# An attention kernel's hand-written step table: side jobs moved by a few steps, and a clean-up of non-finite values written in another form

## The chip, the cores and the metric

The kernel runs on one core of one Trainium2 chip. The metric is the device time of one execution in microseconds (us), and its median over the runs shown. One execution was recorded by the hardware profiler; every row in this document comes from such a record.

## What is computed

Eight sequences of 64 tokens (512 tokens, width 256) go through two layers, each adding its result to `x` after a layer norm. Layer 0: cross-attention to a context of 1601 positions per sequence, an attention over heads, and a gated choice of one of 8 experts. Layer 1: cross-attention to the same context with biases, a linear recurrence over the 64 tokens, and a mixture of the best 2 of 8 experts with hidden width 1024. Cut to what the change touches:

```
def _L0_xattn_ref(q, k, v, Wq, Wk, Wv, Wo):          # also layer 1, with biases
    scores = einsum('bhqd,bhkd->bhqk', qh, kh) * scale   # 16 heads of 16
    out = einsum('bhqk,bhkd->bhqd', softmax(scores), vh)
    return out_heads_merged @ Wo.T

def _L1_attn_ref(x, A, B, C, gamma, beta):
    ... states of the recurrence s = s @ A.T + u_t ...
    act = gelu(einsum('lbn,dn->bld', states, C))
    norm = (act - mean) / sqrt(var + LN_EPS) * gamma + beta
    return nan_to_num(norm, nan=0.0, posinf=1e6, neginf=-1e6)
```

## The kernel before

The main loop runs over 16 **rounds** `g` (8 sequences in layer 0, then the same 8 in layer 1), and each round over 13 **steps** `k`, one for each 128 positions of the context. What each engine does in a step is written out by hand in `STEP_UNITS`; every engine walks the same list in its own instruction stream, and semaphores join them. The units are:

- `S`: the scores of this step's 128 positions for all heads (TensorE). ScalarE turns them into exponentials. The next step's `S` writes the same memory, so it waits for these.
- `W`: weights times values, from the exponentials of two steps earlier.
- `K0`..`K7` and, for the round after the next, `N0`..`N3`: projections of a quarter of the context to keys. ScalarE copies the result out twice (lines 954, 955), and GpSimd takes the low half (line 559).
- `V0`..`V6`: projections to values. In layer 0 ScalarE copies them out, in layer 1 VectorE (line 1186).
- `P0`..`P15`: scores against the high half of the keys, of which VectorE takes the maximum (line 1199, `mpart`). All `P` units share one place in PSUM, so each waits for the maximum of the one before.
- `T` and `O`: the maxima turned into a row, and the softmax sums spread over the heads.

Keys and values are projected from the context in two halves of 16-bit numbers: `ch` (high, copied by ScalarE in `split_ctx`, line 938) and `cl` (low, subtracted by VectorE, line 1174). In layer 0 each round splits the context of the round after the next in four jobs, one in each step of `CTX_STEPS`. `N0` and `N1` (steps 9 and 10) need the first two jobs; `N2` (step 11) needs all four, by a wait of TensorE on `clo_done`. Each engine does a step's units first, then `split_ctx`, then the step's **events**:

- `stage` (`STAGE_AT`): eight pieces of weights are split into halves, by ScalarE and then VectorE (lines 918 to 926, 1158, 1166). Both wait for the load.
- `power` (`POWERS_AT`): two small matmuls and a copy.
- `FIRST`: the chain from a layer norm to layer 0's queries, `q_stats` to `q_store`, one event a step. `MID`: the chain of layer 0's attention over heads and expert choice, and then layer 1's queries, with `q_make` at offset 23. `SSM`: the chain of the recurrence, with `g_norm` and `g_clean`, and the router. An offset counts steps from step 6 of the round after a pair of sequences is done. The last of the four `SSM` chains runs behind the loop, with nothing beside it.
- `q_store`: six VectorE instructions (lines 1344 to 1347), then three DMAs of SyncE.

VectorE also copies the sums of a round out of PSUM (`take_sums`, line 1226) in step 2 of the next round; `W` of step 3 waits for it. It divides by them in step 4 (behind `O`) and in step 5, each time with a reciprocal and a product (lines 1216, 1219). After the loop, at about 783 us, comes the mixture of experts, which the change doesn't touch.

Of the kernel before, what the change touches and what calls it, by code (L numbers as in the profile page):

```python
# [9 lines left out]
ALU = mybir.AluOpType  # L10
# [6 lines left out]
B = 8  # L17
# [7 lines left out]
S = 1601  # L25
# [15 lines left out]
CLAMP = 1e6  # L41
# [32 lines left out]

SECOND_BANK = ("V3", "V5", "K4", "K5", "K7", "V1", "N1", "N3")
OWN_UNITS = ("V2", "V3", "V4", "V5", "V6")
CTX_STEPS = {3: 0, 5: 1, 7: 2, 9: 3}
PRING = 4


# [2 lines left out]
MID = {0: ["out"], 1: ["a_norm"], 2: ["a_turn"], 3: ["a_v"], 4: ["a_qk"], 5: ["a_e"], 6: ["a_p"], 7: ["a_w"],  # L83
       8: ["a_z"], 9: ["a_x"], 10: ["f_norm"], 13: ["f_turn"], 14: ["f_gate"], 15: ["f_pick"], 16: ["f_0"],
       17: ["f_1"], 18: ["f_2"], 19: ["f_3"], 20: ["f_end"], 21: ["q_norm"], 22: ["q_turn"], 23: ["q_make"],
       27: ["q_store"]}
SSM = {0: ["out"], 1: ["s_norm"], 2: ["s_turn"], 3: ["s_u"], 4: ["s_0"], 5: ["s_1"], 6: ["s_2"], 7: ["s_3"],
       8: ["s_4"], 9: ["s_5"], 10: ["s_y"], 11: ["g_stats"], 12: ["g_norm"], 13: ["g_clean"], 14: ["m_stats"],
       15: ["m_norm"], 16: ["m_turn"], 17: ["r_logits"], 18: ["r_pick"]}
QUERIES = ["q_stats", "q_norm", "q_turn", "q_make", "q_store"]  # L90
FIRST = {(0, 0): 1, (1, 4): 2, (1, 9): 3}
STAGE_JOBS = 8
STAGE_AT = {(0, 2): 1, (0, 6): 2, (0, 8): 3, (0, 10): 4, (0, 12): 5, (1, 1): 6, (1, 10): 7}
POWERS_AT = {(0, 7): 0, (0, 9): 1, (0, 11): 2, (0, 12): 3, (1, 0): 4}
SPLIT_AT = {(G - 1, 9): 0, (G - 1, 11): 1}


# [37 lines left out]
def has_unit(name, g):  # L135

    return name in ("S", "W") or 0 <= round_of(name, g) < G
# [96 lines left out]
def build(nc, d, out):  # L234
    with ExitStack() as ctx:
# [153 lines left out]
        def _(sp):  # L389
# [107 lines left out]
            for g in range(G):  # L497
                for k in range(KT):
                    if k == 1 and g + 1 < G:
                        restack(g + 1, 0)  # L500
                        if g:
                            load_queries(g + 1)
                    if k == 8 and g + 1 < G:
                        restack(g + 1, 1)
                        if g + 2 < G:
                            load_high_queries(g + 2)
                    if k in (4, 6) and g + 2 < B:
                        load_ctx(4 * (g + 2) + k // 2)
                    if k in (8, 10) and g + 3 < B:
                        load_ctx(4 * (g + 3) + k // 2 - 4)  # L510
                    if k in (4, 6) and B <= g + 2 < G:
                        load_parts(g + 2, k // 2 - 2)
                    if k == 12 and g + 2 < B:
                        store_parts(g + 2)
                    for name, layer, t in events(g, k):
                        event(name, layer, t)
                        if name == "stage" and t + 2 < STAGE_JOBS:
                            load_stage(t + 2)
                    if (g, k) == (2, 0):
                        sp.wait_ge(sem("stage_lo"), STAGE_JOBS)  # L520
                        load(aw[:, :, :, :], d["aw"], "aw_in")
                        sp.wait_ge(sem("q_mm"), TT)
                        load(wq[:, :, :], d["wq"][1], "wq1_in")
                    if (g, k) == (B, 8):
                        sp.wait_ge(sem("xo_mm"), TT)
                        load(wo[:, :, :], d["wo"][1], "wo1_in")
                    if (g, k) == (B + 3, 0):
                        sp.wait_ge(sem("f_m"), TT)
                        load(rows[:, 0:2, :], d["rows"][:, 4:6, :], "gamma_in")
                    if (g, k) == (G - 1, 1):  # L530
                        sp.wait_ge(sem("main_mm"), 2 * KT * (G - 1))
                        for w in range(3):
                            load(w32[:, w, :], d["wgu"][w], f"w_in{w}")
# [598 lines left out]
        def _(dve):  # L1132
            chained = [0]

            def link(ins):

                chained[0] += 1
                ins.then_inc(sem("dve_chain"), 1)
                dve.wait_ge(sem("dve_chain"), chained[0])
# [82 lines left out]
            def take_sums(r):  # L1222

                dve.wait_ge(sem("pv_mm"), KT * (r + 1))
                need(dve, "oT_done", 2 * r)
                nc.vector.tensor_copy(osum[:, :, :], pvb).then_inc(sem("o_copied"), 1)
# [41 lines left out]
            def event(name, layer, t):  # L1268
# [65 lines left out]
                elif name in ("f_1", "f_2", "f_3"):  # L1334
                    add_expert_pair(t, int(name[2]) - 1)
                elif name == "f_end":
                    add_expert_pair(t, 3)
                    dve.wait_ge(sem("f_add"), 8 * t + 8)
                    stats(xt)
                elif name == "q_store":  # L1340
                    q = TT * layer + t
                    dve.wait_ge(sem("q32_done"), q + 1)
                    need(dve, "q_out", 48 * q)
                    link(nc.vector.tensor_copy(qh[:, :, :], q32[:, :, :]))
                    link(nc.vector.tensor_tensor(ql[:, :, :], q32[:, :, :], qh[:, :, :], ALU.subtract))
                    for n in range(4):
                        ins = nc.vector.tensor_scalar(qb[:, :, :, n // 2, n % 2, :],
                                                      qh[:, :, :].rearrange("p m (b q) -> p b m q", b=2),
                                                      small[:, SM_HEAD + n:SM_HEAD + n + 1], None, ALU.mult)
                    ins.then_inc(sem("qb_ready"), 1)  # L1350
                elif name in ("s_0", "s_1", "s_2", "s_3", "s_4", "s_5"):
                    i = int(name[2])
                    back = 1 << i
                    dve.wait_ge(sem("scan_mm"), 6 * t + i + 1)
                    nc.vector.tensor_tensor(st_s[:, :, back:NQ], st_s[:, :, back:NQ],
                                            mid[0:N, 0:2 * (NQ - back)].rearrange("n (b q) -> n b q", b=2),
                                            ALU.add).then_inc(sem("scan"), 1)
                elif name == "g_stats":
                    dve.wait_ge(sem("gelu"), t + 1)
                    stats(g_a[:, :])  # L1360
                elif name == "g_norm":
                    link(norm(stats_index(name, layer, t), g_n[:, :], g_a[:, :]))
                    if t == 0:
                        dve.wait_ge(sem("gamma_in"), 16)
                    link(nc.vector.tensor_tensor(g_a[:, :], g_n[:, :], rows[:, 0, :], ALU.mult))
                    link(nc.vector.tensor_tensor(g_n[:, :], g_a[:, :], rows[:, 1, :], ALU.add))
                elif name == "g_clean":
                    link(nc.vector.tensor_scalar(g_f[:, :], g_n[:, :], 0.0, 0.0, ALU.mult, ALU.is_equal))
                    nc.vector.tensor_scalar(g_m[:, :], g_n[:, :], F32_MAX, None, ALU.is_gt)
                    link(nc.vector.tensor_tensor(g_z[:, :], xt, g_n[:, :], ALU.add))  # L1370
                    nc.vector.copy_predicated(xt, g_f[:, :], g_z[:, :])
                    link(nc.vector.scalar_tensor_tensor(g_a[:, :], g_n[:, :], -F32_MAX, g_m[:, :], ALU.is_lt,
                                                        ALU.subtract))
                    link(nc.vector.scalar_tensor_tensor(xt, g_a[:, :], -CLAMP, xt, ALU.mult, ALU.add))
                elif name in ("q_stats", "m_stats"):
                    stats(xt)
                elif name == "r_logits":
                    dve.wait_ge(sem("r_mm"), t + 1)
                    nc.vector.tensor_copy(lgm[:, t:2 * TT:TT, :], mid[:, 0:2 * E].rearrange("p (r e) -> p r e", r=2))\
                      .then_inc(sem("lgm_in"), 1)  # L1380
                    dve.wait_ge(sem("lgm_in"), t + 1)
                    leading_two(slice(t, 2 * TT, TT), t)
                elif name == "r_pick":
                    combine(slice(t, 2 * TT, TT), t)
# [26 lines left out]
            for g in range(G):  # L1411
                for k in range(KT):
                    for name in STEP_UNITS[k]:
                        if name not in ("S", "W") and has_unit(name, g):
                            after_unit(name, round_of(name, g))
                        if k == SUMS_STEP and name == "P2" and g:
                            take_sums(g - 1)
                    if k == DIVIDE_STEP and g:
                        divide(g - 1, 1)
                    if k in CTX_STEPS and g + 2 < B:  # L1420
                        split_ctx(4 * (g + 2) + CTX_STEPS[k])
                    for name, layer, t in events(g, k):
                        event(name, layer, t)
# [127 lines left out]
```

## Time and profile before

| | |
|---|---|
| runs | 1074.62, 1070.47, 1075.81 us; median 1074.62 |
| the profiled execution | 1074.62 us |
| its span, first to last instruction | 1072.8 us |
| mean granted TensorE clock | 0.963 of full |
| rounds 1 to 15, from one `take_sums` to the next | 36 to 50 us each |
| end of the last round to the first expert work | 749 to 783 us |

The span and the profiled execution's own time differ by 1.8 us, which lie outside the instructions. A time like "134.33" below is in us from the start of the span.

### The profile page before, as it was taken

The page shows a single profiled execution, that of the slowest core. Times are in us where ns is not written, and L with a number is a line of the kernel's source. Part 1 is how long each engine was busy: PE and PEld are TensorE (multiplying, and loading weights), DVE is VectorE, ACT ScalarE, POOL GpSimd, SP SyncE. Part 2 cuts the span into 40 slices and gives each one's busy share as a digit, 9 for nine tenths or more (in the row PEclk, how much of TensorE's full clock was granted, in tenths as well). Part 3 has the DMA queues.
Part 4 walks back from the last instruction along what each step waited for, and adds up shares of the span by engine and source line. Part 5 has one row for each costly group of instructions (what it writes and reads, how often), then busy time and mean ns, then how long its engine had stood idle before and what let it go on. Part 6 is the DMA issues. An engine that isn't in the chain of part 4 may idle for free.

```text
span 1072.8 us, 34683 instructions
## 1 busy us (share of the span) xinstructions
PE 961.8 (90%) x15092; PEld 611.9 (57%) x15092; DVE 634.4 (59%) x1055; ACT 554.0 (52%) x1028; POOL 149.2 (14%) x182
## 2 busy tenths in 40 slices
PE   5869889998999999999997998896378999999998
PEld 2436556656656666665664665564255444445887
DVE  5746765667385576666858767755456544356332
ACT  4548776676576666557566556556066221222210
POOL 4302112111111211112112112100000000000000
PEclk9989999999999999999999999997579999999999
DMA  7586376453734343452354434251001322223210
GB/s 269 147 288 209 98 217 157 135 175 80 194 105 144 96 119 97 118 146 69 108 128 114 114 100 117 53 167 45 36 1 40 113 83 90 106 88 109 79 40 21
DMA packets 70461, 123.72 MB, mean 115 GB/s; under 512 B 34420, under 2 KB 45716, under 8 KB 67048
## 3 DMA queue, kind: packets, MB, share of 16 engines
q1 hardware_dynamic: 69480, 119.84, 38.0%
q8 instruction: 121, 1.98, 0.8%
q0 software_dynamic: 544, 1.34, 0.4%
q10 hardware_dynamic: 288, 0.33, 0.1%
q14 instruction: 28, 0.23, 0.1%
HBM read 64.81 MB, written 17.31 MB: 77 GB/s over the span
## 4 chain that ended last, share of the span: by engine, by line
PE 70%; DVE 13%; ACT 8%; issue 4%; DMA 2%; SPq 1%; POOL 0%; ACTq 0%; DVEq 0%
PE ps L607 68%; DVE mpart L1199 4%; ACT p L980 3%; PE ps L858 1%; DMA stage<-in_wkv 1%; DVE rinv L1216 1%; SPq L391 1%; ACT ch L938 1%; DVE cl L1174 1%; ACT kh L955 1%; ACT k L954 1%; DMA c32a<-in_ctxT 1%; PE ps L742 1%; ACT wh L991 1%; DVE wl L1230 0%
## 5 line engine op out<-in xcount | busy, mean ns | idle before, releaser
L1199 DVE TENSOR_REDUCE mpart<-ps 128x2 f32<-128x800 f32 (+1 forms) x256 | 252.6, 988 | 134.6 <-PE ps L607 133.8
L980 ACT ACTIVATE p<-ps 128x512 f32<-128x512 f32 (+1 forms) x416 | 225.5, 595 | 190.4 <-PE ps L607 189.4
L559 POOL TENSOR_TENSOR kl<-k,kh 128x400 f16<-128x400 f32 (+1 forms) x128 | 117.6, 919 | 477.3 <-ACT kh L955 477.3
L607 PE MATMUL ps<-p,v 128*17 128x64 f32 x6656 | 133.9, 224 | 1.0 <-issue 0.5
L1230 DVE SCALAR_TENSOR_TENSOR wl<-w,wh 128x2048 f16<-128x2048 f32 x24 | 55.0, 2292 | 126.3 <-ACT wh L991 126.3
L607 PEld LDWEIGHTS ps<-p,v 128*17 128x17 f32 x6656 | 99.9, 99 | 38.9 <-issue 36.9
L607 PE MATMUL ps<-wvh,ch 128*128 128x256 f16 (+1 forms) x416 | 115.8, 278 | 1.5 <-issue 1.5
L607 PE MATMUL ps<-wvh,cl 128*128 128x256 f16 (+1 forms) x416 | 115.0, 276 | 0.0
L607 PE MATMUL ps<-wvl,ch 128*128 128x256 f16 (+1 forms) x416 | 114.9, 276 | 0.0
L607 PE MATMUL ps<-kh,qbcur 64*128 64x400 f16 (+1 forms) x512 | 87.8, 341 | 29.1 <-DVE mpart L1199 26.2
L607 PEld LDWEIGHTS ps<-qcur,ks 64*128 64x128 f16 (+1 forms) x3328 | 62.2, 97 | 77.1 <-issue 48.6
L607 PE MATMUL ps<-qcur,ks 64*128 64x64 f16 (+1 forms) x3328 | 86.8, 193 | 21.4 <-ACT p L980 18.0
L991 ACT ACTIVATE wh<-w 128x2048 f16<-128x2048 f32 x24 | 45.8, 1910 | 112.6 <-PE ps L607 112.6
L607 PE MATMUL ps<-xch,wh 128*128 128x512 f16 x256 | 97.6, 381 | 0.0
L607 PE MATMUL ps<-xcl,wh 128*128 128x512 f16 x256 | 97.4, 380 | 0.0
L607 PE MATMUL ps<-xch,wl 128*128 128x512 f16 x256 | 97.4, 380 | 0.0
L607 PE MATMUL ps<-ch,wkh 128*128 128x400 f16 (+1 forms) x256 | 89.3, 349 | 6.3 <-ACT kh L955 3.5
L607 PE MATMUL ps<-cl,wkh 128*128 128x400 f16 (+1 forms) x256 | 88.5, 346 | 0.0
L607 PE MATMUL ps<-ch,wkl 128*128 128x400 f16 (+1 forms) x256 | 88.4, 345 | 0.0
L607 PE MATMUL ps<-wh,ih 128*128 128x256 f16 x256 | 69.8, 273 | 0.0
L607 PE MATMUL ps<-wh,il 128*128 128x256 f16 x256 | 69.8, 273 | 0.0
L607 PE MATMUL ps<-wl,ih 128*128 128x256 f16 x256 | 69.8, 273 | 0.0
(204 smaller groups left out, 1388.8 us busy)
## 6 DMA issues: line engine op xcount, KB each, us to landing
ks<-kh SPq DMA_DIRECT2D x256, 100.1 KB
w<-in_wgu SPq DMA_DIRECT2D x16, 1024.0 KB, 4.8
ks<-kl SPq DMA_DIRECT2D x128, 100.1 KB
w<-in_wd SPq DMA_DIRECT2D x8, 1024.0 KB, 4.8
c32a<-in_ctxT SPq DMA_DIRECT2D x16, 400.5 KB, 5.1
cparts<-ch SPq DMA_DIRECT2D x8, 800.5 KB, 7.3
cparts<-cl SPq DMA_DIRECT2D x8, 800.5 KB, 8.7
c32a<-in_ctxT SPq DMA_DIRECT2D x12, 400.0 KB, 3.3
```

The source lines that it names most:

```text
L391: sp.dma_start(dst, src).then_inc(sem(name), 16)
L559: nc.gpsimd.tensor_tensor(kl[:, mt, k0:k0 + w], k32[:, ku % 2, 0:w], kh[:, mt, k0:k0 + w], ALU.subtract).then_inc(sem("klo_done"), 1)
L607: return nc.tensor.matmul(o, lhsT, rhs, start=start, stop=stop, skip_group_check=shared)
L742: last = nc.tensor.transpose(mid[:, P * kc:P * kc + P], src[:, P * kc:P * kc + P], ident[:, :])
L858: last = nc.tensor.transpose(ps[:, 4 + 2 * (i % 2) + kc, P * t:P * t + P], xc[:, i % 2, t, P * kc:P * kc + P], ident[:, :])
L938: nc.scalar.activation(ch[u][:, kc, k0:k0 + w], c32[s][:, 0:w], ACT.Copy).then_inc(sem("chi_done"), 1)
L954: nc.scalar.activation(k32[:, i % 2, 0:w], o[:, 0:w], func, **how).then_inc(sem("k32_done"), 1)
L955: nc.scalar.activation(kh[:, mt, k0:k0 + w], o[:, 0:w], func, **how).then_inc(sem("khi_done"), 1)
L980: nc.scalar.activation(p32[0:n, step % PRING, BANK * side:BANK * side + BANK], ps[0:n, side, :], ACT.Exp, scale=DH ** -0.5).then_inc(sem(" ...
L991: nc.scalar.activation(wh[:, w % 2, :], w32[:, w % 3, :], ACT.Copy, scale=W_SCALE)\
L1199: nc.vector.reduce_max(mpart[:, j0:j0 + 3:2, quarter], o.rearrange("p (b c) -> p b c", b=2)[:, :, 0:w], AX.X).then_inc(sem("max_done"), 1)
L1230: nc.vector.scalar_tensor_tensor(wl[:, w % 2, :], w32[:, w % 3, :], W_SCALE, wh[:, w % 2, :], ALU.mult, ALU.subtract).then_inc(sem("wlo_do ...
```

## The change

The context splits go from steps 3, 5, 7, 9 to steps 4, 6, 8, 10, and their loads one step later as well. `q_store` of layer 1's queries goes from offset 27 to 24, which is from step 7 to step 4 of rounds 4, 6, 8 and 10. The query chains of tiles 2 and 3 start in (1, 0) and (1, 6), where they started in (1, 4) and (1, 9); a pair is (round, step). The stage and power events move. `take_sums` goes, on VectorE, from behind `P2` to the place of `S`: the list of step 2 is `V4 P2 V5 S P3`, so it now comes behind the copy of `V5`. `g_clean` is written with seven linked instructions and a memset where there were six instructions, two of them without a link (`link` makes VectorE wait for the end of the instruction).

```
-CTX_STEPS = {3: 0, 5: 1, 7: 2, 9: 3}
+CTX_STEPS = {4: 0, 6: 1, 8: 2, 10: 3}
...
-       27: ["q_store"]}
+       24: ["q_store"]}
...
-FIRST = {(0, 0): 1, (1, 4): 2, (1, 9): 3}
+FIRST = {(0, 0): 1, (1, 0): 2, (1, 6): 3}
-STAGE_AT = {(0, 2): 1, (0, 6): 2, (0, 8): 3, (0, 10): 4, (0, 12): 5, (1, 1): 6, (1, 10): 7}
-POWERS_AT = {(0, 7): 0, (0, 9): 1, (0, 11): 2, (0, 12): 3, (1, 0): 4}
+STAGE_AT = {(0, 3): 1, (0, 5): 2, (0, 7): 3, (0, 9): 4, (0, 12): 5, (1, 7): 6, (1, 12): 7}
+POWERS_AT = {(0, 6): 0, (0, 8): 1, (0, 10): 2, (0, 11): 3, (1, 5): 4}
...
-                    if k in (4, 6) and g + 2 < B:
+                    if k in (5, 7) and g + 2 < B:
                         load_ctx(4 * (g + 2) + k // 2)
-                    if k in (8, 10) and g + 3 < B:
+                    if k in (9, 11) and g + 3 < B:
                         load_ctx(4 * (g + 3) + k // 2 - 4)
...
                     link(nc.vector.tensor_tensor(g_a[:, :], g_n[:, :], rows[:, 0, :], ALU.mult))
+                    link(nc.vector.memset(g_z[:, :], 0.0))
                     link(nc.vector.tensor_tensor(g_n[:, :], g_a[:, :], rows[:, 1, :], ALU.add))
                 elif name == "g_clean":
                     link(nc.vector.tensor_scalar(g_f[:, :], g_n[:, :], 0.0, 0.0, ALU.mult, ALU.is_equal))
-                    nc.vector.tensor_scalar(g_m[:, :], g_n[:, :], F32_MAX, None, ALU.is_gt)
-                    link(nc.vector.tensor_tensor(g_z[:, :], xt, g_n[:, :], ALU.add))
-                    nc.vector.copy_predicated(xt, g_f[:, :], g_z[:, :])
-                    link(nc.vector.scalar_tensor_tensor(g_a[:, :], g_n[:, :], -F32_MAX, g_m[:, :], ALU.is_lt,
-                                                        ALU.subtract))
-                    link(nc.vector.scalar_tensor_tensor(xt, g_a[:, :], -CLAMP, xt, ALU.mult, ALU.add))
+                    link(nc.vector.copy_predicated(g_z[:, :], g_f[:, :], g_n[:, :]))
+                    link(nc.vector.tensor_scalar(g_m[:, :], g_n[:, :], F32_MAX, CLAMP, ALU.is_gt, ALU.mult))
+                    link(nc.vector.tensor_tensor(g_z[:, :], g_z[:, :], g_m[:, :], ALU.add))
+                    link(nc.vector.tensor_scalar(g_m[:, :], g_n[:, :], -F32_MAX, -CLAMP, ALU.is_lt, ALU.mult))
+                    link(nc.vector.tensor_tensor(g_z[:, :], g_z[:, :], g_m[:, :], ALU.add))
+                    link(nc.vector.tensor_tensor(xt, xt, g_z[:, :], ALU.add))
...
                     for name in STEP_UNITS[k]:
-                        if name not in ("S", "W") and has_unit(name, g):
+                        if name == "S":
+                            if k == SUMS_STEP and g:
+                                take_sums(g - 1)
+                        elif name != "W" and has_unit(name, g):
                             after_unit(name, round_of(name, g))
-                        if k == SUMS_STEP and name == "P2" and g:
-                            take_sums(g - 1)
```

## Rows read from the trace of the kernel before

**Rows 1.** The page, busy time of TensorE and the chain that ended last.

```profile
PE 961.8 (90%) x15092; PEld 611.9 (57%) x15092; DVE 634.4 (59%) x1055; ACT 554.0 (52%) x1028; POOL 149.2 (14%) x182
...
PE 70%; DVE 13%; ACT 8%; issue 4%; DMA 2%; SPq 1%; POOL 0%; ACTq 0%; DVEq 0%
```

**Rows 2.** The waits: who waited for whom, us in total, times, longest.

```profile
PEld ps L607 <- DVE mpart L1199: 38.0, 48, 2.7
```

**Rows 3.** Timeline of round 0: start, duration, instruction, idle before and releaser.

```profile
67.96 0.63 ACT L918 ACTIVATE wkh<-stage 128x512 f16<-128x512 f32 x1 [10.15 <-DMA stage<-in_wkv]
...
70.13 0.61 PE L607 MATMUL ps<-qcur,ks 64*128 64x64 f16 x16 [7.29 <-ACT p L980]
71.39 0.52 PE L607 MATMUL ps<-kh,qbcur 64*128 64x400 f16 x2 [0.65 <-DVE mpart L1199]
...
76.81 0.34 PE L607 MATMUL ps<-kh,qbcur 64*128 64x400 f16 x2
```

**Rows 4.** Timeline of round 1, steps 9 to 11.

```profile
132.13 0.41 PE L607 MATMUL ps<-qcur,ks 64*128 64x64 f16 x16
...
134.33 0.41 PE L607 MATMUL ps<-qcur,ks 64*128 64x64 f16 x16
...
134.84 0.64 PE L607 MATMUL ps<-p,v 128*17 128x64 f32 x32
...
135.29 1.10 DVE L1174 TENSOR_TENSOR cl<-c32a,ch 128x800 f16<-128x800 f32 x1 [1.29 <-ACT ch L938]
...
136.54 0.33 PE L607 MATMUL ps<-ch,wkh 128*128 128x400 f16 x1 [1.06 <-DVE cl L1174]
```

**Rows 5.** Timeline of TensorE, four waits of rounds 1 and 3.

```profile
110.80 0.34 PE L607 MATMUL ps<-kh,qbcur 64*128 64x400 f16 x2 [1.95 <-DVE mpart L1199]
...
140.34 0.45 PE L607 MATMUL ps<-qcur,ks 64*65 64x64 f16 x16 [0.96 <-ACT p L980]
...
141.51 0.51 PE L607 MATMUL ps<-kh,qbcur 64*128 64x400 f16 x2 [0.72 <-DVE mpart L1199]
...
219.43 0.34 PE L607 MATMUL ps<-kh,qbcur 64*128 64x400 f16 x2 [0.59 <-DVE mpart L1199]
```

**Rows 6.** Timeline of round 4, steps 5 and 7.

```profile
253.36 0.34 PE L607 MATMUL ps<-kh,qbcur 64*128 64x400 f16 x2 [0.28 <-DVE mpart L1199]
...
263.47 0.28 DVE L1344 CAST qh<-q 128x256 f16<-128x256 f32 x1
...
264.24 0.87 DVE L1347 TENSOR_SCALAR qb<-qh,small 128x256 f16<-128x256 f16 x4
...
266.40 0.34 PE L607 MATMUL ps<-kh,qbcur 64*128 64x400 f16 x2 [2.45 <-DVE mpart L1199]
```

**Rows 7.** Timeline of round 12, steps 2 and 3.

```profile
601.68 0.41 DVE L1226 COPY osum<-ps 128x256 f32<-128x256 f32 x1
602.01 0.68 DVE L1186 SCALAR_TENSOR_TENSOR v<-ps,rows 128x512 f32<-128x512 f32 x1
...
602.27 1.09 PE L607 MATMUL ps<-p,v 128*17 128x64 f32 x64
```

**Rows 8.** Timeline of VectorE behind the loop, the last `g_clean`.

```profile
773.27 0.29 DVE L1368 TENSOR_SCALAR g_f<-g_n 128x256 uint32<-128x256 f32 x1
...
774.26 0.45 DVE L1371 COPY_PREDICATED x<-g_f,g_z 128x256 f32<-128x256 uint32 x1
...
775.06 0.42 DVE L1374 SCALAR_TENSOR_TENSOR x<-g_a,x 128x256 f32<-128x256 f32 x1
```

**Rows 9.** Instructions by line and form: count, busy us, mean ns, idle before.

```profile
L1410 DVE MEMSET ps<- 128x256 f32 x1 | 0.3, 272 | 0.1
```

**Rows 10.** Busy time by stretch; the number behind POOL's is the granted clock.

```profile
66.00:76.30 10.30, 5.51 (x63) 3.10 (x64) 7.09 (x12) 5.35 (x12) 0.89 (x1) 0.50 0.78 274
...
267.40:270.80 3.40, 3.40 (x34) 1.57 (x37) 0.42 (x2) 0.71 (x2) 0.00 (x0) 0.50 0.66 180
```

## The prediction

> **What bounds the kernel now.** I read the page's busy times first: TensorE is busy for 961.8 of 1072.8 us, and the chain that ended last lies on it for 70%, on VectorE for 13%, on ScalarE for 8% [rows 1]. So the loop is TensorE's instruction stream plus its waits, and a side job costs something only where TensorE ends up waiting for it. Second, the waits: the weight loads of TensorE waited 38.0 us in 48 places for a maximum that VectorE was late with [rows 2]. Third, the timeline around every place that the change moves, to see which of the three engines comes last there. The reader should look in each for the order in which one engine's work stands in its stream, as a moved job is done only when its engine comes to it. Last, the granted clock by stretches [rows 10].
>
> **The context splits, one step later.** Look at round 1. `S` of step 9 ends at 132.54. ScalarE takes the exponentials and the two copies of `N0`, then copies `ch`; VectorE subtracts `cl` until 136.39; `N2` starts at 136.54 [rows 4]. So from the end of that step's `S` to `N2` lie 4.0 us of ScalarE and VectorE in series. TensorE itself was ready at 135.48, when `W` of step 10 ended, and waited 1.06 us [rows 4]. After the change the same series starts at the end of `S` of step 10, 134.74 [rows 4], so `N2` starts at 138.74: 2.2 us later, a wait of 3.3 us. The chain is as long as before, and a whole step of cover (2.2 us) is gone.
>
> - Round 0 has the same picture (a wait of 0.7 us before): +2.2 us.
> - Rounds 2 and 4 run a large matmul event (`a_qk`, 2.0 us) in step 10, which hides part: +1.1 and +1.3 us.
> - Rounds 3 and 5 run `f_1` there (1.7 us), and had no wait: +1.8 us each.
>
> Sum +10.4 us. Bounds: 0, if the 4.0 us shrink because ScalarE has less to do ahead of it, to +13.2 us, which is 2.2 us in each of six rounds.
>
> Something goes away in the same rounds. With the third job out of step 7, VectorE is free for the maximum of `P10`: three waits of `P11`, of 0.88, 0.59 and 0.59 us (rounds 2, 3, 5; one of them in [rows 5]), go, and in round 0 some 0.6 us of small waits behind `N2`. That is -2.6 us. In step 4 the first job stands behind the first division, ahead of the maximum of `P6`, and waits there for ScalarE's copy. `P7` comes about 0.2 us later in rounds 2, 3 and 5, and `f_pick` behind the third job costs some 0.25 us twice: +1.2 us. The loads behind the splits move with them; no wait for a context load stands in the loop, so I cost them at nothing, covered by a distance of three steps to their use.
>
> **The first stage event.** In round 0 ScalarE stood at `stage` 1 for 10.15 us, until the load had landed at 67.96, and with it everything behind it: TensorE waited 7.29 us for exponentials, then 0.65 us for a maximum [rows 3]. One step later the wait still ends at 67.96, as the issue order of the loads ahead of it is the same, but TensorE now has `S`, `P5`, `W` and `V6` to do meanwhile. It doesn't keep that gain: `P7`, at 76.81 [rows 3], needs VectorE's maximum of `P6`. Behind the stage job stand the maximum of `P5`, a split and `q_store`, in the old order and in the new, which gives 76.2. With the small waits behind it I take -1.0 us; bounds 0 and -7.9 us, the whole wait.
>
> **Round 1's events.** The 1-partition stage pieces cost ScalarE 2.1 us and VectorE 1.2 us in series. Piece 6 goes from (1, 1), where it cost 1.95 us [rows 5], to (1, 7), ahead of the same pattern of two `V` and two `P`: 2.05 us. Piece 7 goes from (1, 10), where it cost 0.96 and 0.72 us [rows 5], to (1, 12), with step 0 of round 2 as cover: about 0.55 us. The query chain of tile 2 puts its `q_store` ahead of `P6` of round 1 (+1.5 us), and a wait of 0.83 us for its norm goes. Sum -0.4 us; bounds -3 and +3. The powers are 0.44 us of TensorE wherever they stand.
>
> **`q_store` in step 4.** It costs VectorE 1.64 us, from 263.47 to 265.11 [rows 6]. In step 7 it held up the maximum of `P10`, and `P11` waited 2.45 us [rows 6]; in rounds 6, 8 and 10 the same wait is 0.50, 1.10 and 1.27 us. In step 4 it stands behind the first division and ahead of the maximum of `P6`, for which `P7` already waits (0.28 us, [rows 6]), so all of it is added there. Round 4: with the split's 1.0 us also ahead of `P6`, +2.7 - 2.45 = +0.25. Round 6: +1.7 - 0.5 = +1.2. Rounds 8 and 10: +0.6 and +0.4. Sum +2.4 us. Bounds: -5.3, if it is hidden in step 4, to +5. Its three DMAs are now issued in step 4, ahead of the loads of step 5; SyncE waits for VectorE there, and nothing behind it is due before step 8.
>
> In round 8 the same four `qb` instructions took 1.51 us and not 0.87, with a subtraction of GpSimd beside them. The Trainium skill ("SBUF — State Buffer", Who interferes with whom) says that VectorE and GpSimd share one pair of ports, which one of them holds for a whole instruction. By it `q_store` costs 0.6 us more wherever `kl` runs beside it, and the sum would be +2.4 more; GpSimd has finished `K4`'s part by then.
>
> **`take_sums` behind `V5`.** In layer 1 VectorE copies `V5` out. The copy of the sums ended at 602.09, and `W` of step 3 started at 602.27 [rows 7]. Now `V5`'s copy (0.68) comes first and can start when its matmuls end (601.82), then the sums (0.41): done at 602.87, `W` 0.6 us later. Where an event lies between (rounds 8, 10, 11, 13) it is 0.3 to 0.4 us, in round 9 nothing, in the last 0.3 us. Sum over eight rounds +2.9 us; bounds 0 and +5. In layer 0 the order of VectorE's work is the same as before.
>
> **`g_clean`.** The six instructions took from 773.27 to 775.48, 2.21 us [rows 8]. The seven new ones: three of 0.29 (tensor with scalar), one of 0.45 (the predicated copy) and three of 0.42, with 0.04 us between each pair of linked ones: 2.82 us. The memset is another 0.27 us [rows 9] and a gap. That is +0.9 us for each tile. Behind the loop it is on the path in full. In rounds 11 and 13 it stands ahead of maxima that TensorE waits for (1.42 us), so in full as well; in round 15 no `P` is left, and it is hidden by TensorE's own work. Sum +2.8 us; bounds +0.9 and +4.
>
> **The clock.** After the 2.45 us wait [rows 6] TensorE had the half clock (1.2 GHz) from 267.40 to 270.80; after the long wait of round 0 from 66.00 to 76.30 [rows 10]. Such a short stretch costs half its length, 1.7 us. I expect waits as long as that of [rows 6] in rounds 0, 1, 4, 8 and 10, not each with a stretch behind it, and two stretches of before go (rounds 1 and 4): net one or two more, +2.0 us; bounds -3.4 and +10.
>
> The Trainium skill ("TensorE: Matmul & The Clock Gate", Part 1) says that the half rate is the engine's default and activity lifts it. By that rule every lengthened wait may bring a half-clock stretch; see the second rival.
>
> **Sum**: 10.4 - 2.6 + 1.2 - 1.0 - 0.4 + 2.4 + 2.9 + 2.8 + 2.0 = +17.7 us. The profiled execution took 1074.62 us (span 1072.8), which is also the median. Forecast: 1092 us. A measurement of this kernel can tell about 0.5% (5.4 us) from no change.
>
> **Rivals.**
>
> - *The late `N2` is hidden* (same, or just slower). ScalarE and VectorE, relieved in steps 3, 5, 7 and 9, would come to the last job early enough. For it: both are idle for over 40% [rows 1]. Against: the series starts with the exponentials of the same step, whose `S` TensorE has only just done. Without the 10.4 us and the clock's 2.0: +5.3, 1080 us.
> - *Each longer wait costs a stretch of half clock* (slower still). At nine places (six `N2`, three `P7`) instead of one or two: some +14 us more, 1105 us. For it: the stretches that followed waits before [rows 10]. Against: two waits of 1.7 us in round 11 had none behind them.
> - *The wait for the stage load goes* (faster). The whole 7.9 us and the 2.8 us that the half clock took from 70.7 to 76.3 are saved: -10.7 where I have -1.0. This needs the load landed by about 62 us, where now it is 67.96 [rows 3]. It decides only if the late `N2` is hidden too, as the other terms add 6.3 us: 1070 us. Against: no load ahead of it is moved.
>
> **Chances.** Forecast 0.65, hidden `N2` 0.14, clock 0.14, stage load 0.07. The hidden case, at +5.3 us, lies on the bound of 0.5%, so half of it counts as slower, and 0.06 of the forecast's chance as within the bound: slower 0.59 + 0.14 + 0.07 = 0.80, within 0.5% 0.06 + 0.07 = 0.13, faster 0.07. The range goes from the hidden case to just short of the clock's, 1079 to 1103 us, and leaves out these two ends, the clock's and the stage load's.
>
> **What would show it.** In the changed trace: `N2` waits for `cl` of 2.9 and 3.3 us in rounds 0 and 1, 1.3 to 1.8 in rounds 2 to 5; ScalarE still waits for the stage load to about 68 us; `P7` of rounds 4, 6, 8 and 10 waits 2 to 3 us for `mpart`, and `P11` of the same rounds hardly; `W` in step 3 waits for `osum` in layer 1; from the last `g_norm` to `m_stats` 0.9 us more. I am wrong if `N2` doesn't wait, or if the waits are there and other waits behind them shrink by as much.

## The result

| | before | after |
|---|---|---|
| runs of this comparison, us | 1074.62, 1070.47, 1075.81, 1068.32 | 1097.93, 1103.1, 1099.23, 1100.25 |
| median, us | 1072.55 | 1099.74 |
| ratio after to before | | 1.026, 95% interval 1.0211 to 1.0308 |
| profiled execution, us | 1074.62 | 1102.79 |
| its span, us | 1072.8 | 1100.8 |

The change makes the kernel 2.6% slower, 27 to 28 us. The forecast was 1092 us, +17.7. Direction and range hold; the sum is about 10 us short. The forecast started from 1074.62 us, and the kernel before has a median of 1072.55 us here and of 1070.1 to 1070.8 us in the comparisons below, so differences say more than times.

The page of the kernel after, which answers to [rows 1]:

```profile
PE 970.1 (88%) x15092; PEld 614.2 (56%) x15092; DVE 639.4 (58%) x1063; ACT 554.5 (50%) x1028; POOL 148.8 (14%) x182
...
PE 73%; DVE 13%; ACT 6%; issue 4%; DMA 2%; SPq 1%; POOL 0%; ACTq 0%; DVEq 0%
```

Read it as two parts. TensorE stood idle for 1100.8 - 970.1 = 130.7 us, where it was 1072.8 - 961.8 = 111.0 before: +19.7. The same 15092 matmuls took 8.3 us longer. The forecast had +15.7 for the waits and +2.0 for the clock.

The waits of the kernel after (who waited for whom, us in total, times, longest), of which the first answers to [rows 2]:

```profile
PEld ps L607 <- DVE mpart L1199: 48.9, 36, 6.7
...
PEld ps L607 <- ACT p L980: 17.6, 26, 2.3
PE ps L607 <- DVE cl L1174: 12.3, 7, 3.4
...
PE ps L607 <- DVE oT L1219: 4.3, 2, 2.7
PE ps L607 <- DVE osum L1226: 3.6, 8, 0.7
```

Fewer waits for `mpart` (36, not 48), but longer. Not all of the 10.9 us between 38.0 and 48.9 is new: the longest, 6.7 us, is the wait behind the stage load of round 0, which before was put down to the exponentials. The same row of the kernel before shows it, with a longest wait of 7.7 us:

```profile
PEld ps L607 <- ACT p L980: 27.2, 33, 7.7
```

Six of the seven waits for `cl` are `N2`. Those for `oT` include one that the forecast did not have.

Timeline of the kernel after, TensorE, in order of time (start, duration, instruction, idle before and releaser). In round 0 are the stage event, as in [rows 3], and `N2`; in round 1 the events, as in [rows 5], and `N2`, as in [rows 4]; the last is in round 2:

```profile
70.90 0.51 PE L607 MATMUL ps<-kh,qbcur 64*128 64x400 f16 x2 [6.45 <-DVE mpart L1199]
...
96.61 0.33 PE L607 MATMUL ps<-ch,wkh 128*128 128x400 f16 x1 [3.38 <-DVE cl L1174]
...
123.79 0.34 PE L607 MATMUL ps<-kh,qbcur 64*128 64x400 f16 x2 [2.76 <-DVE mpart L1199]
...
126.42 0.69 PE L607 MATMUL ps<-am 64*64 64x64 f32 x4 [1.61 <-DVE oT L1219]
...
139.11 0.34 PE L607 MATMUL ps<-kh,qbcur 64*128 64x400 f16 x2 [1.76 <-DVE mpart L1199]
...
148.93 0.49 PE L607 MATMUL ps<-ch,wkh 128*128 128x400 f16 x1 [3.25 <-DVE cl L1174]
...
169.41 0.26 PE L607 MATMUL ps<-p,v 128*17 128x64 f32 x1 [2.48 <-issue]
```

The same view of step 5 of round 4, where the wait of step 7 in [rows 6] now stands, and of rounds 8 and 10:

```profile
271.91 0.51 PE L607 MATMUL ps<-kh,qbcur 64*128 64x400 f16 x2 [2.76 <-DVE mpart L1199]
...
457.85 0.34 PE L607 MATMUL ps<-kh,qbcur 64*128 64x400 f16 x2 [2.36 <-DVE mpart L1199]
...
549.37 0.34 PE L607 MATMUL ps<-kh,qbcur 64*128 64x400 f16 x2 [2.35 <-DVE mpart L1199]
```

Round 12, VectorE and TensorE, against [rows 7]. The sums are copied behind `V5`, and `W` waits 0.61 us:

```profile
626.97 0.69 DVE L1186 SCALAR_TENSOR_TENSOR v<-ps,rows 128x512 f32<-128x512 f32 x1
627.58 0.42 DVE L1226 COPY osum<-ps 128x256 f32<-128x256 f32 x1
...
628.05 1.09 PE L607 MATMUL ps<-p,v 128*17 128x64 f32 x64 [0.61 <-DVE osum L1226]
```

Behind the loop, VectorE's `g_clean` and the transpose of `xm` that ends TensorE's wait for this chain, against [rows 8]:

```profile
801.44 0.27 DVE L1366 MEMSET g_z<- 128x256 f32 x1
...
802.20 0.29 DVE L1369 TENSOR_SCALAR g_f<-g_n 128x256 uint32<-128x256 f32 x1
...
804.59 0.42 DVE L1375 TENSOR_TENSOR x<-x,g_z 128x256 f32<-128x256 f32 x1
...
807.10 0.66 PE L742 MATMUL ps<-ident,xm 128*128 128x128 f32 x2 [8.60 <-DVE xm L1150]
```

That last wait was 7.61 us before, so +1.0:

```profile
777.57 0.66 PE L742 MATMUL ps<-ident,xm 128*128 128x128 f32 x2 [7.61 <-DVE xm L1150]
```

The granted clock (the number behind POOL's), against [rows 10]; 1.00 is 2.4 GHz and 0.50 is 1.2 GHz. The first three stretches lie in the waits of rounds 0, 1 and 4, or behind them:

```profile
66.30:79.30 13.00, 7.74 (x90) 3.57 (x94) 7.89 (x14) 7.07 (x14) 1.78 (x2) 0.51 0.71 233
124.40:130.80 6.40, 4.79 (x84) 2.66 (x72) 2.59 (x4) 1.22 (x3) 0.00 (x0) 0.50 0.41 115
271.40:277.40 6.00, 5.49 (x91) 3.00 (x91) 3.56 (x5) 1.24 (x3) 0.69 (x1) 0.50 0.51 137
...
458.50:461.90 3.40, 3.40 (x64) 1.70 (x56) 2.21 (x4) 0.61 (x2) 0.11 (x1) 0.57 0.84 259
549.40:552.80 3.40, 3.40 (x92) 2.17 (x93) 2.99 (x4) 0.96 (x2) 0.72 (x1) 1.00 0.73 198
```

The last two rows are a lesson of their own. The waits ahead of them are alike (2.36 and 2.35 us); behind the first TensorE had nearly the half clock and did 64 matmuls in 3.4 us, behind the second it had the full clock and did 92.

### The profile page after: what moved, and what is told of

The parts are those of the page before. It is cut to its first block, busy times and chain, and to the rows that moved or that the text cites. A ratio compares the mean times of both kernels' runs of the same rounds, so it can differ in the third digit from the quotient of the medians.

```text
span 1100.8 us, 34691 instructions
## 1 busy us (share of the span) xinstructions
PE 970.1 (88%) x15092; PEld 614.2 (56%) x15092; DVE 639.4 (58%) x1063; ACT 554.5 (50%) x1028; POOL 148.8 (14%) x182
## 3 DMA queue, kind: packets, MB, share of 16 engines
q0 software_dynamic: 544, 1.34, 0.3%
## 4 chain that ended last, share of the span: by engine, by line
PE 73%; DVE 13%; ACT 6%; issue 4%; DMA 2%; SPq 1%; POOL 0%; ACTq 0%; DVEq 0%
PE ps L607 71%; DVE mpart L1199 3%; ACT p L980 2%; DVE rinv L1216 2%; DVE cl L1174 2%; PE ps L858 1%; DMA stage<-in_wkv 1%; SPq L391 1%; DMA c32a<-in_ctxT 1%; ACT ch L938 1%; PE ps L742 1%; ACT kh L955 1%; ACT k L954 1%; ACT wh L991 1%; DVE oT L1219 0%
```

## The experiments

**The change in four parts.** Each is put into the kernel before by itself. `c1_splits_only` has the context splits and their loads:

```
-CTX_STEPS = {3: 0, 5: 1, 7: 2, 9: 3}
+CTX_STEPS = {4: 0, 6: 1, 8: 2, 10: 3}
...
-                    if k in (4, 6) and g + 2 < B:
+                    if k in (5, 7) and g + 2 < B:
...
-                    if k in (8, 10) and g + 3 < B:
+                    if k in (9, 11) and g + 3 < B:
```

> The kernel before with the context splits and their loads one step later, and nothing else. Theory 1 (the waits are as worked out, and the clock was sized too small): N2 waits in rounds 0 to 5, about 3 us in rounds 0 and 1 and 1 to 1.5 us in rounds 2 to 5, which is +9 to +10 us in waits, and new half-clock stretches add 2 to 4 us: 1084 to 1088 us. Theory 2 (most of the excess lies in the events of rounds 0 and 1, not in the clock): +8 to +9 us and no more half-clock time than before, 1081 to 1083 us. If the late N2 were absorbed by other waits: within 5 us of before.

Measured: median 1080.11 us, ratio 1.0096 (1.0066 to 1.0127), +10 us. TensorE, `N2` in rounds 0, 1, 2 and 3:

```profile
94.69 0.49 PE L607 MATMUL ps<-ch,wkh 128*128 128x400 f16 x1 [3.25 <-DVE cl L1174]
...
145.79 0.49 PE L607 MATMUL ps<-ch,wkh 128*128 128x400 f16 x1 [1.72 <-DVE cl L1174]
...
190.46 0.33 PE L607 MATMUL ps<-ch,wkh 128*128 128x400 f16 x1 [1.34 <-DVE cl L1174]
...
236.43 0.33 PE L607 MATMUL ps<-ch,wkh 128*128 128x400 f16 x1 [1.07 <-DVE cl L1174]
```

The late `N2` is real, and it is the largest single part. The expectations here were worked out from 1074.6 us, and the kernel before took 1070.1 us beside these runs. As a difference, +10 us lies between theory 2 (+8 to +9 us) and theory 1 (+11 to +14 us), nearer to theory 2; the clock of these runs, further down (+1.1 us), agrees with that.

`c2_qstore_only` has `q_store` in step 4:

```
-       27: ["q_store"]}
+       24: ["q_store"]}
```

> The kernel before with layer 1's q_store in step 4 in place of step 7, and nothing else. Both theories: the wait of P11 in rounds 4, 6, 8, 10 goes (2.45, 0.50, 1.10, 1.27 us) and P7 waits 1.6 us longer in each, net +1 to +1.5 us in waits. Theory 1 adds up to two half-clock stretches (+1.7 us each) for the waits of 2.4 us, less the one of round 4: 1074 to 1078 us. Theory 2: 1074 us.

Measured: 1072.27 us, 1.0011 (0.9989 to 1.0032). The waits of `P7` in rounds 4, 6, 8 and 10 are 1.85, 1.85, 2.37 and 2.36 us; what `P11` waited goes, all but 0.88 us in round 4. The part costs too little to be told from nothing; the expected +1 to +1.5 us of waits is within that.

`c3_round01_only` has the three tables of events:

```
-FIRST = {(0, 0): 1, (1, 4): 2, (1, 9): 3}
+FIRST = {(0, 0): 1, (1, 0): 2, (1, 6): 3}
-STAGE_AT = {(0, 2): 1, (0, 6): 2, (0, 8): 3, (0, 10): 4, (0, 12): 5, (1, 1): 6, (1, 10): 7}
-POWERS_AT = {(0, 7): 0, (0, 9): 1, (0, 11): 2, (0, 12): 3, (1, 0): 4}
+STAGE_AT = {(0, 3): 1, (0, 5): 2, (0, 7): 3, (0, 9): 4, (0, 12): 5, (1, 7): 6, (1, 12): 7}
+POWERS_AT = {(0, 6): 0, (0, 8): 1, (0, 10): 2, (0, 11): 3, (1, 5): 4}
```

> The kernel before with only the stage, power and first-layer query events moved as in the change. Theory 1: waits about 0 to +3 us in rounds 0 and 1, and some half-clock time; 1072 to 1078 us. Theory 2 (the events of rounds 0 and 1 cost the rest by themselves): +6 to +9 us, 1079 to 1082 us. The new wait of power 4 in step 5 of round 1 for the division is there in both, 1 to 1.6 us, as is a wait of P7 of round 1 of 2 us or more.

Measured: 1077.92 us, 1.008 (1.0062 to 1.0098), +8 us, where the forecast had -1.4 for the two terms. TensorE in rounds 1 and 2 of this kernel:

```profile
112.72 0.34 PE L607 MATMUL ps<-kh,qbcur 64*128 64x400 f16 x2 [1.86 <-DVE mpart L1199]
...
115.34 0.69 PE L607 MATMUL ps<-am 64*64 64x64 f32 x4 [1.71 <-DVE oT L1219]
...
129.58 0.51 PE L607 MATMUL ps<-kh,qbcur 64*128 64x400 f16 x2 [3.01 <-DVE mpart L1199]
...
159.01 0.22 PE L607 MATMUL ps<-p,v 128*17 128x64 f32 x1 [2.76 <-issue]
```

As a difference this is what theory 2 expected of the events (+6 to +9 us). There are two waits that the forecast did not see. Power 4 writes the bank `mid` that `O` also uses, so in step 5 it waits until VectorE has divided (`oT`). And three jobs of VectorE meet ahead of one maximum in step 7:

```profile
125.14 1.03 DVE L1174 TENSOR_TENSOR cl<-c32a,ch 128x800 f16<-128x800 f32 x1 [1.55 <-ACT ch L938]
126.09 0.40 DVE L1150 TENSOR_SCALAR xn<-x,mv,rstd 128x256 f32<-128x256 f32 x1
127.28 1.22 DVE L1166 SCALAR_TENSOR_TENSOR fb<-stage,fb 1x1024 f16<-1x1024 f32 x1 [0.79 <-ACT fb L926]
128.53 0.99 DVE L1199 TENSOR_REDUCE mpart<-ps 128x2 f32<-128x800 f32 x1
```

The split, the norm of the query chain, an idle 0.79 us until ScalarE has split the stage piece, and VectorE's share of that piece. The forecast added the moved jobs one by one to a free pattern.

`c4_sums_clean_only` has `take_sums` behind `V5` and the new `g_clean`, with the lines of the change above.

> The kernel before with only take_sums behind V5 and the new form of g_clean. Both theories: +2.9 us from W waiting for the sums in layer 1 (eight waits of 0.2 to 0.6 us) and +3.2 us from the clean-up (1.1 us in rounds 11 and 13, 1.0 us behind the loop); no new half-clock stretch: 1078 to 1080 us. The rival, that the sums are absorbed by later waits of the same round: +3 us, 1076 us.

Measured: 1077.11 us, 1.0068 (1.0044 to 1.0093), +7.3 us; forecast for the two terms +5.7, which lies in the interval. `W` waits 0.61 us for `osum` in round 12 and the transpose of `xm` 8.60 us, as in the whole change.

The four parts add to 2.55%, and the whole change is 2.6%. So far this looks like a plain sum with one term wrong, the events' (+0.8%, not -0.1%).

**The events one by one.** Which of the three tables costs it? `e1_first_only`, `e2_stage_only` and `e3_power_only` have one line each of the diff of `c3_round01_only`, `FIRST`, `STAGE_AT` or `POWERS_AT`.

> The kernel before with only the query chains of tiles 2 and 3 started earlier (1, 0) and (1, 6). The four parts measured so far add up, and the events of rounds 0 and 1 together cost 7.8 us where the prediction had -1.4. Theory C (most of it is power 4, which in step 5 shares its PSUM bank with the division): this one alone costs 0 to +2 us. Theory D (q_store of tile 2 ahead of P6 and the stage pieces ahead of P10 cost the most): +2 to +4 us, with P7 of round 1 waiting about 2.5 us.

Measured: 1074.71 us, 1.0032 (1.0012 to 1.0053), +3.4.

> The kernel before with only the stage events moved. Theory C: -2 to +1 us, as the wait for the first stage load shrinks and the 1-partition pieces cost what they did. Theory D: +2 to +4 us, with P11 of round 1 waiting 2 to 3 us and the first two steps of round 2 waiting for exponentials and maxima. A rival of both, that a load of instructions comes late once the large loads of round 2 are issued earlier (a wait of some 2.5 us put down to issue in step 3 of round 2): then it shows here too.

Measured: 1067.58 us, 0.9968 (0.9947 to 0.9989), -3.4. TensorE's wait for the first stage event is 5.75 us here, and 7.29 and 0.65 us in [rows 3]. That pair alone doesn't show the gain, as the load landed at 64.43 us here and at 67.96 us there; all traces are set side by side below, under the first stage event. The -3.4 us is also less than either theory expected.

> The kernel before with only the power events moved. Theory C: +3 to +5 us, TensorE waiting 1.6 us for the second half of the division ahead of power 4 in round 1, and a half-clock stretch behind it. Theory D: the 1.6 us wait is there and costs just that, +1 to +2 us or less.

Measured: 1072.47 us, 1.0008 (0.9987 to 1.0029), +0.9. The 1.71 us wait for `oT` is in its trace, so the reading of the bank holds; its price alone is within the noise. The theory that power 4 is most of the loss fell.

The three add to +0.9 us and together cost 7.8. A pair was left to try. `h1_first_stage` has the two lines of `FIRST` and `STAGE_AT`:

> The kernel before with the query chains and the stage events moved, the power events as before. One by one the three moves cost +3.4, -3.4 and +0.9 us, which is +0.9, and together +7.8. Theory E (the query chain and the stage piece 6 meet in steps 7 and 8 of round 1: norm, maximum, stage split and P10's maximum in a row on VectorE): most of the excess is in this pair, +5 to +7 us, with P11 of round 1 waiting about 3 us. Theory F (power 4 waits for the division that the query chain's q_store has pushed back): this pair is near 0, and the third move brings the rest.

Measured: 1073.86 us, 1.0032 (1.0012 to 1.0052), +3.4, as much as `FIRST` alone. The meeting in step 7 is there (3.02 us in round 1), yet theory E, by which this pair is most of the 8 us, fell, and so did theory F, by which it is near 0: the third table brings the rest (0.48%). With intervals of 0.2% each way, part of that may be noise.

**In the place where they stand.** `h3_after_events_back` is the changed kernel with the three tables as they were before:

```
-FIRST = {(0, 0): 1, (1, 0): 2, (1, 6): 3}
+FIRST = {(0, 0): 1, (1, 4): 2, (1, 9): 3}
...
```

> The changed kernel with the stage, power and first query events back where they were. If their cost is what they cost together on the kernel before, 7.8 us, and the parts add: 1090 to 1093 us. If it is the sum of the three taken one by one, 0.9 us: 1097 to 1100 us.

Measured: 1096.46 us, 1.0239 (1.0212 to 1.0266). Taking the events back gives only 0.2%, some 2 to 3 us, and not 8. By the two intervals this is 0.2% with 0.55% each way, which by itself does not exclude 8 us; against `h2_after_aw_later` below, which ran beside it and takes as long as the changed kernel, it is 0.27% with 0.37% each way, at most 7 us. Three parts that cost 1.75% one by one cost 2.39% together; the difference of 0.64% has some 0.5% each way. So the sum of the first experiment was right by luck: one term is smaller in its place, and something else grows.

`h2_after_aw_later` asks about the wait in which TensorE waited for no engine ("issue", 2.48 us), which appeared together with the earlier queries: with those done early, two weight loads start at once in round 2. It is the changed kernel with these loads four steps later:

```
-                    if (g, k) == (2, 0):
+                    if (g, k) == (2, 4):
                         sp.wait_ge(sem("stage_lo"), STAGE_JOBS)
                         load(aw[:, :, :, :], d["aw"], "aw_in")
...
```

> The changed kernel with the loads of aw and wq (1.3 MB) at (2, 4) in place of (2, 0). In the changed kernel, in the one with only the events of rounds 0 and 1, and in the one with only the query chains, TensorE waits 2.5 to 3.0 us for nothing but issue early in round 2, and in none of the others. If that wait is a load of instructions that comes late behind the large loads, it goes: 1095 to 1098 us against some 1099. If it stays, it has another cause, and the time is that of the changed kernel.

Measured: 1099.12 us, 1.0266 (1.0241 to 1.0292). The wait is gone from that place and the time is what it was. The link between loads and wait is shown by this one pair of traces; that the wait costs the kernel its 2.5 us is not. Such waits stand elsewhere too: 1.47 us late in round 4 of the kernel before, 1.55 us there in this one.

**Where the rest is: the clock, over all runs.** Every run has its span and its mean granted clock. Span times (1 - clock) is half of the time spent at the half clock, and so the most that the clock can have cost. Split that way, as means over the runs (the profiled ones included; those of the kernel before are from the three comparisons of the experiments, and the changed kernel's five are from the first comparison, where the kernel before was some 2 us slower), in us; the rows below the first are differences:

| kernel | runs | span | span x (1 - clock) | the rest |
|---|---|---|---|---|
| before | 63 | 1068.7 | 37.5 | 1031.3 |
| c1_splits_only | 6 | +9.4 | +1.1 | +8.2 |
| c2_qstore_only | 12 | +1.2 | -0.5 | +1.7 |
| c4_sums_clean_only | 6 | +6.2 | -0.4 | +6.6 |
| sum of these three | | +16.8 | +0.2 | +16.5 |
| h3_after_events_back, the three together | 5 | +26.1 | +10.7 | +15.4 |
| c3_round01_only, on the kernel before | 6 | +7.3 | +5.0 | +2.3 |
| the events on top of h3 (after less h3) | 5 and 5 | +3.8 | +1.7 | +2.1 |
| the whole change | 5 | +29.9 | +12.4 | +17.5 |
| h2_after_aw_later | 5 | +28.2 | +12.1 | +16.1 |

The standard errors of the means are 0.4 to 1.8 us. Read the two columns downwards. The rest adds up: 16.5 against 15.4 for the three, 2.3 against 2.1 for the events. The clock doesn't: three parts whose runs show no change of it one by one (+0.2 in sum) cost up to 10.7 us together, a difference with a standard error of 2.8 us. `h2_after_aw_later` shows the loss of the whole change again. So the interaction appears in the clock's column. Since TensorE is idle in parts of the half-clock stretches, the true price is below this bound; the profiled pair has 8.3 us in the time of the matmuls.

If the price is far below the bound, some of the interaction would lie in the waits after all. The profiles speak against that: TensorE's idle time (span less busy) is up by 11.0, 3.2 and 6.2 us in the three parts, 20.4 in sum, and by 20.0 us in `h3_after_events_back`. These are single executions, so it is support and no proof.

For the three tables of events the columns are +2.8, -2.5 and +1.2 (clock) and +1.0, -0.6 and -0.3 (rest) one by one, and +5.0 and +2.3 together. So most of what they cost together on the kernel before also stands in the clock's column, but these differences are not clear of the noise.

**A better version.** The same readings say what to do with the kernel before: start the first stage event later, as its load is late, move `q_store` by one step only, and hold the late stage piece away from the split. `f1_better`:

```
-       27: ["q_store"]}
+       26: ["q_store"]}
...
-STAGE_AT = {(0, 2): 1, (0, 6): 2, (0, 8): 3, (0, 10): 4, (0, 12): 5, (1, 1): 6, (1, 10): 7}
+STAGE_AT = {(0, 4): 1, (0, 6): 2, (0, 8): 3, (0, 10): 4, (0, 12): 5, (1, 1): 6, (1, 10): 7}
```

> The kernel before with the first stage piece in (0, 4) in place of (0, 2) and layer 1's q_store at offset 26 (step 6 of rounds 4, 6, 8, 10, where VectorE stands idle 1.4 us until the output projection). By the account of waits: the stage wait of 7.9 us in round 0 shrinks by 2 to 5 us, the waits of P11 (2.45, 0.50, 1.10, 1.27 us) go, together -5 to -9 us: 1062 to 1066 us. If what TensorE gains is lost to VectorE's backlog as in the change: -3 to -5 us.

Measured: 1060.96 us, 0.9915 (0.9883 to 0.9947), -9 us, at the far end of what the account of waits expected. `f2_better` moves the last stage piece too:

```
-STAGE_AT = {(0, 4): 1, (0, 6): 2, (0, 8): 3, (0, 10): 4, (0, 12): 5, (1, 1): 6, (1, 10): 7}
+STAGE_AT = {(0, 4): 1, (0, 6): 2, (0, 8): 3, (0, 10): 4, (0, 12): 5, (1, 1): 6, (1, 12): 7}
```

> The kernel before with the first stage piece in (0, 4), the last one in (1, 12) in place of (1, 10), and layer 1's q_store at offset 26. Without the last stage move it took 1061.0 us (0.9915 of before). The waits of 0.96 and 0.72 us in steps 12 and 0 go, and some 0.5 to 1.0 us come in round 2: 1059 to 1061 us.

Measured: 1058.97 us, 0.9888 (0.9866 to 0.991): 11.8 us less than the kernel before beside it, and some 40 less than the changed one. The two versions can't be told apart. The first stage event in the trace of `f2_better`, TensorE, and its page:

```profile
65.82 0.51 PE L607 MATMUL ps<-kh,qbcur 64*128 64x400 f16 x2 [4.70 <-DVE mpart L1199]
70.01 0.51 PE L607 MATMUL ps<-kh,qbcur 64*128 64x400 f16 x2 [1.02 <-DVE mpart L1199]
```

```profile
PE 954.2 (90%) x15092; PEld 608.5 (58%) x15092; DVE 635.1 (60%) x1055; ACT 554.0 (52%) x1028; POOL 149.3 (14%) x182
```

Idle time is 103.6 us, 7.4 less than before. Over its six runs, split as in the table above, the span is 11.4 us shorter: 7.4 in the rest and 4.0 in the clock's column, the latter with a standard error of 2 us.

## Why the prediction was right in sign and too small

- **The late `N2`: right.** Forecast +10.4, from waits of 2.9 and 3.3 us in rounds 0 and 1 and of 1.1 to 1.8 after. Read: 3.38, 3.25, 1.34, 1.07, 1.34 and 1.06, which is 9.7 more than before. The rival that it is hidden is refuted by the four rows of `c1_splits_only` and its +1.0%.
- **Waits that go, and step 4: right in kind, too small in step 4.** The three waits of `P11` are gone. What the `P` units of steps 4 and 5 wait for `mpart` grew by 0.5, 0.3 and 0.6 us in rounds 2, 3 and 5, where the forecast had 0.2 each, and `f_pick` costs 0.73 us twice and not 0.25. Over rounds 2, 3 and 5 what is left beside `N2` and the issue wait comes to about 0, where these rounds had -0.9.
- **The first stage event: agrees, but not shown by the pair.** 7.29 and 0.65 us became 6.45 and 0.66, which is -0.8 against -1.0. Over all traces the first of these waits is 4.55 to 8.24 us in the seven kernels with the event in (0, 2), mean 6.9, and 4.13 to 8.38 us in the five with it in (0, 3), mean 6.4. So it moves by more from kernel to kernel than by the change. The rival that the wait goes asked for the load by about 62 us. In the changed kernel it came at nearly the same time as before (ScalarE went on at 67.47, and at 67.96 before), and in no kernel before 63.26.
- **Round 1's events: this term failed.** Forecast -0.4, bounds -3 and +3. From the copy of the sums in round 1 to that in round 2 the changed kernel took 53.1 us, and the kernel before 43.3: a third of the whole loss. Between the two profiles TensorE's idle time there, without `N2` and with the issue wait just behind it, is some 5 us up: `P7` 2.76 where `P` waited 1.95, power 4 1.61, `P11` 1.76, issue 2.48. Missed were the bank that power 4 shares with `O`, and the meeting of three jobs in step 7. On the kernel before, the tables cost 7.8 us; in the changed kernel they cost 2 to 3. By one pair of traces, round 0 gives some of it back: in `h3_after_events_back` the second split (step 6) stands in one step with stage piece 2, and a `P` waits 1.16 us there and two issue waits of 1.06 and 0.61 us follow; with the new tables these places are apart, and the waits are 0.94 and 0.40 us.
- **`q_store` in step 4: right.** Forecast +2.4, with waits of 2 to 3 us; read +1.9 (rounds 4, 6, 8, 10: waits of 2.76, 1.86, 2.36 and 2.35 in step 5, none in step 7). The rule of shared ports was left out of the sum because GpSimd would be done by then. In the changed trace it is so: line 1347 has 32 instructions of at most 289 ns. Before, its groups of four took 1.50 to 1.56 us in rounds 6, 8 and 10, with single instructions of up to 970 ns, beside a subtraction of GpSimd. The rule of the Trainium skill ("SBUF — State Buffer", Who interferes with whom), that one of the two holds the shared ports for a whole instruction, agrees with both:

```profile
L1347 DVE TENSOR_SCALAR qb<-qh,small x32: 278/281/289, 13.5 to 547.8; 128x256 f16<-128x256 f16 x32
```

- **`take_sums`: right.** Forecast +2.9; eight waits of 0.0 to 0.61 us, in sum 2.9.
- **`g_clean`: right.** Forecast +2.8; +1.1 in each of rounds 11 and 13 and +1.0 behind the loop, in sum 3.2. The seven instructions take from 802.20 to 805.01, 2.8 us, as worked out.
- **The clock: this term failed most.** Forecast +2.0, bounds -3.4 and +10. Profiled, the matmuls took 8.3 us more; over all runs the most that the clock can have cost is +12.4 us. The forecast took the change in the clock to be small since it counted only the waits as long as those of [rows 6]. The rival that every lengthened wait costs a stretch is not right either: `c1_splits_only` lengthens six waits and its runs show no clear loss of clock (+1.1 us, standard error 1.8), and two alike waits of the changed kernel were followed by different clocks. But its 1105 us (1106 by its own terms, 1074.62 + 17.7 + 14) lies nearer to the 1099.74 than the forecast does (5.3 or 6.6 us off, against 7.7): a term between the two was due. The Trainium skill ("TensorE: Matmul & The Clock Gate", Terms) puts the penalty at the throttled time by (1 - K/N), half of it here, which is the column of the table. Among the 29 runs of the kernel before in one comparison, the span grows by about 0.5 us for each us of that column (0.6 and 0.5 in the two others), so for small differences this kernel shows less than that rule. This is a fit over runs whose other times vary as well, and no experiment.

So the waits came out at +17.5 to +19.7 against +15.7, and the clock at 8 to 12 against 2. The terms of the waits as read above add to some 22 us; the kernel before had issue waits of 1.47 and 0.53 us, in rounds 4 and 2, that the changed one has not, and the first is in no term. One of the prediction's chances is misplaced: the stage-load rival's 1070 us is 0.4% below 1074.62, which by the prediction's own bound of 0.5% is no change, and it was counted as faster. What stays open: why splits, `q_store` and sums together lose clock that none of them loses alone. The table shows that they do, not by which of the lengthened waits; the profiles of single executions differ too much in the places of their half-clock stretches to say.

## What to carry to other kernels

Cost a moved job in the step where it arrives, together with all that already stands there on each engine and with the memory that it shares: a bank in use (1.61 us), a third job ahead of one maximum (1.76 us) and a wait that no term had (issue, 2.48 us) made a term of -0.4 into some +5 us of idle time. Waits added up over the parts of this change within the noise, the clock did not: when a change lengthens many waits of the engine that sets the time, give the clock a term of its own, and read it from the mean clock of many runs. Take a part out of the changed kernel as well as putting it into the old one; the events cost 8 us by the one and 2 to 3 by the other.

## What the hardware showed beside this

- In the 63 runs of the kernel before, the mean clock was 0.959 to 0.971, which moves span x (1 - clock) between 31 and 44 us for the same code. One profile therefore doesn't settle a clock term of this size: the twelve experiments' profiles have 952.7 to 963.7 us of matmul time for the same 15092 matmuls.
- TensorE waited 2.47 to 3.04 us for nothing that the profile shows ("issue") around the start of round 2 in each of the four kernels that had the earlier queries and the loads at (2, 0), and not there with the loads four steps later. What it is stays open.
